# Sixteen unread bf16 products of the identity per superblock in the attention passes of a graph network

## The diff under test

A function `keep_warm` issues matmuls with the bf16 identity as weights and the identity, repeated four times, as the moving operand: 512 columns each, written to the first half of bank 0. It does so only where `conv` is None. Nothing reads what they write: the next transposes of the one-hot matrix overwrite it. Ahead of the first six TensorE waits until ScalarE has copied out the transposes of the superblock before. Per superblock there are six ahead of the first sum group, six after the product with the destination scores, and four after the third sum group. In the last two steps of a pass, which have no `n`, there are none.

```diff
+                def keep_warm(n, count):
+
+                    for j in range(count if conv is None else 0):
+                        pe.matmul(flip_b[:, 0:512], g.identb[:, :], g.identb[:, :].unsqueeze(1).to_broadcast([P, 4, P]),
+                                  start=True, stop=True)
+
                 def step(n, m, o):
 
                     bins = []
                     if o:
+                        if n:
+                            hold(pe, flipped_kept, number(n))
+                            keep_warm(n, 6)
                         sum_group(o, 0)
                     if n:
                         flip_onehot(n)
...
                         spread_dst(n, bins)
                     if n and conv is not None:
                         spread_half(n, 0, bins)
+                    if n:
+                        keep_warm(n, 6)
                     if o:
                         sum_group(o, 2)
+                    if n:
+                        keep_warm(n, 4)
                     if m and conv is not None:
                         turn_top(m)
                     if n and conv is not None:
```

## The computation

```python
# first layer, three times (l = 0, 1, 2); N nodes, H = 4 heads of 32
ht = jnp.einsum('nd,rdo->nro', h, W_rel[l])
h_rel = segment_sum(ht[src, etype], dst) + h @ W_loop[l] + b_rel[l]
z = (h @ W_gat[l]).reshape(n, H, DH)
e = leaky_relu(el[src] + er[dst], 0.2)
m = segment_max(e, dst)
ex = exp(e - m[dst])
h_gat = segment_sum((ex / segment_sum(ex, dst)[dst])[:, :, None] * z[src], dst)
...
# third layer
alpha = leaky_relu(x_i . att_src + x_j . att_dst + ef . att_edge, 0.2)
out = segment_sum(xl[src] * softmax_over_dst(alpha)[..., None], dst)
```

## Where the time went without the edit

| what | value |
|---|---|
| median of 3 runs | 14356.55 us (14356.05 to 14357.35) |
| profiled execution, its own time | 14342.18 us |
| span of the profiled execution | 14340.2 us |
| mean granted TensorE clock of the core | 0.735 |
| TensorE matmuls, busy | 9174.1 us (64%), 52858 instructions |
| TensorE weight loads, busy | 7341.3 us (51%) |
| VectorE, busy | 10778.2 us (75%) |
| ScalarE, busy | 2811.2 us (20%) |
| GpSimd, busy | 6934.6 us (48%) |
| L1144, the sums, rows from `h`: matmuls | 2374.2 us busy, 713.6 us idle before them |
| L1246 and L1253, the two scans | 1542.9 us and 1496.3 us busy, 2338 and 2267 ns each |
| L1121, turning the scores | 957.4 us busy, 678.8 us idle before it |

### Profiler output for the unedited kernel

One profiled execution on the slowest core, in us unless ns is written; L12 is line 12 of the kernel. 1 busy time (PEld: TensorE's weight loads), 2 busy tenths in 40 slices (PEclk: granted clock), 3 DMA queues, 4 the chain that ended last, 5 costly groups with the idle time before them and its releaser, 6 DMA issues. The chain is left out here.

```text
span 14340.2 us, 209660 instructions
## 1 busy us (share of the span) xinstructions
PE 9174.1 (64%) x52858; PEld 7341.3 (51%) x52859; DVE 10778.2 (75%) x16335; ACT 2811.2 (20%) x4518; POOL 6934.6 (48%) x7719
## 2 busy tenths in 40 slices
PE   4662677767777677773555544887366666566664
PEld 3552345543555445553555533666256666566664
DVE  7666488854888568885777766888687777677777
ACT  0110222213222222221333321222100000000000
POOL 3773067720777137750666523776144444244442
PEclk8555888878888788876777765555587777777776
DMA  4335743337333563341444431223133334233333
GB/s 178 112 113 138 289 121 99 99 42 303 102 99 99 146 221 99 100 88 29 126 122 122 122 65 36 51 51 46 43 101 93 94 93 87 78 94 94 94 94 67
DMA packets 720171, 1523.50 MB, mean 106 GB/s; under 512 B 364796, under 2 KB 416586, under 8 KB 680628
## 3 DMA queue, kind: packets, MB, share of 16 engines
q0 software_dynamic: 306624, 795.04, 24.0%
q1 hardware_dynamic: 413427, 727.07, 15.1%
HBM read 1050.48 MB, written 471.10 MB: 106 GB/s over the span
## 5 line engine op out<-in xcount | busy, mean ns | idle before, releaser
L967 POOL DMA_INDIRECT h<-table,edges_ring x3984 | 3781.9, 949 | 1405.7 <-issue 1143.4
L1144 PE MATMUL bank<-h,edges_onehot 128*128 128x260 f32 (+1 forms) x7968 | 2374.2, 437 | 713.6 <-DVE h L1292 572.2
L1144 PEld LDWEIGHTS bank<-h,edges_onehot 128*128 128x128 f32 x7968 | 1657.7, 257 | 1086.5 <-issue 676.6
L967 POOL DMA_INDIRECT edges_rows<-table,edges_ring x1512 | 1477.3, 977 | 489.1 <-issue 409.5
L1246 DVE TENSOR_TENSOR_SCAN bank<-edges_fresh,edges_top,bank 4x1024 f32<-4x1024 bf16 x660 | 1542.9, 2338 | 151.4 <-PE bank L1121 151.2
L956 POOL COPY edges_ring<-src_idx 128x8 uint32 (+1 forms) x440 | 83.7, 191 | 3033.9 <-PE bank L1144 1362.7
L1253 DVE TENSOR_TENSOR_SCAN edges_top<-edges_fresh,bank 4x1024 f32<-4x1024 bf16 x660 | 1496.3, 2267 | 0.5 <-issue 0.3
L1121 PE MATMUL bank<-ident,edges_score 128*4 128x128 f32 x5280 | 957.4, 343 | 678.8 <-DVE edges_score L1276 608.3
L1312 DVE TENSOR_TENSOR acc<-acc,bank 128x260 f32 (+1 forms) x2640 | 918.1, 348 | 233.3 <-PE bank L1144 72.9
L1998 POOL DMA_INDIRECT rec<-dst,slots x782 | 797.4, 1020 | 433.7 <-issue 433.1
L1195 ACT ACTIVATE edges_onehotT<-bank 128x1024 bf16<-128x1024 bf16 (+1 forms) x550 | 563.3, 1024 | 2229.2 <-PE bank L1086 1118.6
(11 more groups left out here) (345 smaller groups left out, 17974.0 us busy)
## 6 DMA issues: line engine op xcount, KB each, us to landing
table<-x SPq DMA_DIRECT2D x154, 1040.0 KB, 7.9
edge_score<-edge_feat SPq DMA_DIRECT2D x220, 512.0 KB, 3.5
table<-h SPq DMA_DIRECT2D x77, 1040.0 KB, 7.9
table<-source_typed_rows SPq DMA_DIRECT2D x63, 1040.0 KB, 8.1
h<-table,edges_ring POOLq DMA_INDIRECT x3984
edge_feat<-edge_score SPq DMA_DIRECT2D x110, 512.0 KB
dst_row<-dst_rows SPq DMA_DIRECT2D x71, 704.0 KB, 4.2
buf<-rec SPq DMA_DIRECT2D x44, 840.0 KB, 5.3
```

Of the source, the lines that this page charges most:

```text
L967: pool.indirect_dma_start(out=rows[s % R][:, j, :], out_offset=None, in_=table, in_offset=bass.IndirectOffsetOnAxis(ap=ring[:, s * ST + j: ...
L1144: ins = pe.matmul(sum_b[k % 2], onehot[s][:, j, :], rows[s][:, j, A0:W], start=j == k * GT, stop=j == (k + 1) * GT - 1)
```

## A guess before measuring

VectorE and TensorE were taken to pass work back and forth, neither full. From 14,357 us, 410 us lost in the relational passes and 65 us won in the scored one gave 14,700 us, range 14,500 to 14,900 us.

## Measured

The edit cost 2.1% of the run time.

The changed kernel takes 14,667.29 us (median of 8 runs, 14,657.5 to 14,672.41); the kernel before, run beside it, 14,357.42 us (median of 8, 14,355.91 to 14,367.53). The ratio is 1.0212, 95% interval 1.0201 to 1.0224: 310 us slower.

What follows compares the result with a forecast made beforehand.

Steps and rivals of the forecast that it cites:

- The price of a product: On TensorE: 128 columns take about 56 ns, going by eight transposes, so a 512-column product an estimated 0.225 us.
- The first six are free and hold the clock up: Ahead of the first relational sum: six products (1.35 us) fit the 1.98 us gap and should hold the clock up.
- The cost in the relational passes: Before the third and fourth sums: ten products delay the maxima 1.34 us, net 1.25 us by 330, 410 us lost.
- The scored pass gains 65 us: Scored pass: at full clock faster sums and transposes pay for the ten products; some 0.6 us a superblock, 65 us back.
- The strongest way to the other side: Waits before the last sum and transposes absorb the ten products; kernel ends near 14,220 us; chance of faster 0.12.

## Afterwards

### Why the prediction held in the total and missed in two terms

The main cause of the 310 us: ten of the sixteen products stand between the destination product and the last sum of a superblock, a stretch of TensorE's order that ends in something VectorE waits for, and their columns fill more time than was idle there. With the columns of these ten halved, and everything else as in the change, the kernel took 14,272.5 us instead of 14,667.3 us (the kernel before, run beside each, 14,347.0 and 14,357.4 us). The number of instructions is not the cause: it is the same in both. The higher clock is not one either: both kernels have it.

The sum was 14,357 + 410 - 65 = 14,700 us, in a range of 14,500 to 14,900 us; measured were 14,667 us. That the total came so close is luck: two terms were off by over 100 us each, in opposite directions. The terms came out so:

**The price of a product: right.** It was worked out from transposes at both levels of the clock as 0.225 us for 512 columns; they start 0.215 us apart (four in 0.86 us), and 0.43 us apart where the clock is low. The Trainium skill, "TensorE: Matmul & The Clock Gate", section "Back-to-back issue gap", gives about 216 ns for an isolated gap of this size at the higher clock, and its formula for the lower one, columns over 1.2, makes an estimated 427 ns; the trace agrees. The same section gives about 131 ns for a sustained stream of weight loads and matmuls of that size; this trace shows just such a stream at 215 ns, and the measurement decides.

**The first six are free and hold the clock up: right for the whole change, only in part for the six alone.** They filled 1.3 us of the 1.98 us gap ahead of the first sum, and that sum was not late. With these six alone the kernel took 14,363.3 us against 14,347.0 us, but that hides 56 us lost in the relational passes (granted clock 0.93) and 59 us won in the scored one (0.83). Without them the other ten cost 638 us instead of 310 us; in a quarter of the relational superblocks and in 63 of 103 scored ones the clock was then low at the products, and such superblocks took over 13 us.

**The cost in the relational passes: right mechanism, too large.** Predicted were 1.34 us of delay, 1.25 us of it left after a steadier clock, 410 us in all; measured are 247 us, or 0.75 us for each of the 330 superblocks. The last sum starts 1.04 us later, not 1.34 us. Ten products take 2.15 us, not 2.25 us. And the room for them was 1.15 us, not the 0.91 us that the row showed as idle: the next work can start 0.88 us after the third sum's start, where its record, whose end is modelled, had 1.12 us. On the way to the turned maxima the last sum takes 0.97 us to the next start instead of 1.08 us, and VectorE starts its next piece some 0.08 us sooner, so that 0.85 us remain in a superblock that had the higher clock before. Over the 100 superblocks in the middle of a pass the mean grew by 0.83 us, from 10.81 to 11.64 us; those at its ends did not grow, which makes it 0.75 us.

**The scored pass gains 65 us: this step failed.** It lost 50 us. The prediction said that at full clock the sums and transposes nearly halve, "which pays for the ten products", and that 0.6 us a superblock is left over. The clock did rise, from 0.54 to 0.95, and without the cost of the ten it is worth about what was said: with the ten halved, this pass took 1127.6 us against 1187.2 us, 60 us less. But at full length the ten took 109 us more, and the higher clock only just pays for them where it holds: of 103 superblocks away from the ends of the pass, the 70 in which it stayed up take 10.79 us, and the mean of all 103 before the change was 10.83 us. Nothing is left over.

One reason is that part of the faster work lies ahead of the destination product, and that starts 3.6 us after the scan as before. Before, it waited there for ScalarE's copy of the transposes, which ended 3.37 us after the scan's start; now the copy ends after 2.43 us, and TensorE's loads of bin numbers in its instruction stream hold the product back. With these moved ahead of the first sum, a superblock without a drop of the clock takes 10.21 us. Another is that about a third of the superblocks before had the higher clock by their last sums already (10.15 us).

The loss itself is what remains of the low clock: in the other 33 superblocks it drops onto the six products behind the destination product or the sum after them. In one of these the six took 2.40 us in place of 1.46 us, and VectorE waited 1.70 us. These superblocks take 12.49 us on average, which makes 56 us over the pass. In the kernel with the loads moved these drops are gone too, and the pass took 1126.1 us instead of 1236.9 us, all sixteen products included. Why the clock drops just there is open.

**The strongest way to the other side**, 14,220 us if the waits absorbed the ten, did not come about at 512 columns. It was the right thing to fear: at 256 columns for the ten they are absorbed, and the kernel is faster than before, by 0.5%.

So the two errors, 163 us too much and 115 us too little, largely cancelled, by luck. The prediction put nothing on the convolution passes, which get no product; 26 us of the profile's 325 us lie there, and neither error explains them.

### What to carry to other kernels

Filler work for the clock belongs where an engine waits for something slow, and its length must be below that wait at the lower clock too; ahead of what another engine waits for, each column beyond the idle time there is paid. Before counting on a faster engine, look at what its stretch begins with, and at what will hold that start once the engine is faster: here ScalarE's copy held it at 3.6 us, and when that came sooner the loads in the instruction stream held it at the same 3.6 us. And a rise of the mean clock says little by itself: ask onto which instruction the remaining drops fall.

### What the runs showed of the hardware

The mean clock doesn't rank these kernels. Granted 0.93 in the relational passes with only the first six products, they took 56 us more than at 0.84 before, since the drops then fell onto last sums (1.94 us in place of 1.14 us) and such a superblock took 12.12 us; before, they fell onto the earlier sums and the transposes of the one-hot matrix. Where all of the first three sums were slow, about one superblock in six, it took some 11.2 us (11.25 us from 2300.49 to 2311.74); where only the first one or two were, it took about 10.75 us, as at the higher clock. In the same passes a clock of 1.00, with the last ten products halved, was worth 33 us of some 3,565 us.

TensorE loads of register values in the instruction stream show up as idle time put down to "issue" (0.49, 0.62 and 1.04 us here; with the loads moved ahead of the first sum these idle times gave way to a wait for ScalarE's copy). They showed only when the matmuls ahead of them were short: at the lower clock, in the scored pass before, the transposes ahead of the second sum took 1.06 us instead of 0.61 us, and there was no gap behind them.
